# Channels of a layer written out, the second product in two halves over two steps, no empty channel end

## What was changed

The loop over pairs of channels is replaced, on every engine, by the channels written out (the loop over the layers stays). The second product's first half of columns stays at the end of the steps j = 2 and 6, and the second half goes to the end of the steps j = 3 and 7; Et has five buffers instead of four, and VectorE copies the result one step later (at j = 4, and at j = 0 of the next channel; behind the last channel of a layer by itself). In the first channel of a layer the end of the channel before is left out, on all engines, and the spare row with it.

```diff
+ETSLOT = (0, 1, 2, 3, 4, 1, 2, 3)
...
-        Et = sb("Et", P, 4, 2, SCH, HALF)
+        Et = sb("Et", P, TMJ + 1, 2, SCH, HALF)
...
 # tensor engine
-                for piece, n in ((0, TMP), (1, HALF - TMP)):
-                    at = TM0 + piece * WIDE
-                    for k in range(SCH):
-                        for ri in range(2):
-                            for g in range(TMJ):
...
-                                                  Et[:, jg % 4, ri, k, piece * TMP:piece * TMP + n],
+                return products_tm_piece(j, 0, TMP)
+
+            def products_tm_piece(j, piece, n):
+                at = TM0 + piece * WIDE
+                for k in range(SCH):
+                    for ri in range(2):
+                        for g in range(TMJ):
+                            jg = j - TMJ + 1 + g
+                            a = (1 - ri) * B
+                            last = eng.matmul(WR[g * TMCOLS:g * TMCOLS + 2 * B, at:at + n], szT[:, k, jg, a:a + 2 * B],
+                                              Et[:, ETSLOT[jg], ri, k, piece * TMP:piece * TMP + n],
+                                              start=(k == 0 and ri == 0), stop=(k == SCH - 1 and ri == 1))
                 return last
...
-                    if it is not None and (j + 1) % TMJ == TMJ - 1:
-                        products_tm(t + 1, j + 1, it * TMH + (j + 1) // TMJ).then_inc(tm_psum, 1)
+                    if it is not None and j % TMJ == TMJ - 2:
+                        products_tm(t + 1, j + 1, it * TMH + j // TMJ).then_inc(tm_psum, 1)
+                    if it is not None and j % TMJ == TMJ - 1:
+                        products_tm_piece(j, 1, HALF - TMP).then_inc(tm_psum, 1)
...
-                if j == 1:
-                    finish_smears(it, 1 - par)
-                if j == 2:
-                    finish_y(f, 1 - par)
+                if j == 1 and c > 0:
+                    finish_smears(it, 1 - c % 2)
+                if j == 2 and c > 0:
+                    finish_y(it, 1 - c % 2)
...
-                with eng.Fori(0, C // 2) as pair:
-                    even_signal(l * FETCHES + pair + 1)
-                    channel(pair * 2, 0, None)
-                    odd_signal(l * (C // 2) + pair + 1)
-                    channel(pair * 2 + 1, 1, l * FETCHES + pair + 1)
-                even_signal(l * FETCHES + FETCHES)
-                channel(C - 1, 0, None, True)
+                for c in range(C):
+                    it = l * C + c
...
                     for j in range(N):
-                        step(it * N, j, it, it + l, par, fetch, last)
+                        step(it * N, j, it, c, l * FETCHES + c // 2 + 1 if c % 2 == 1 else None, c == C - 1)
...
 # vector engine
-                    if j % TMJ == TMJ - 1:
-                        copy_tm(j // TMJ, it, f)
+                    if j == 0 and c > 0:
+                        copy_tm(1, it - 1)
+                    if j == TMJ:
+                        copy_tm(0, it)
...
+                it = (l + 1) * C
+                eng.wait_ge(tm_psum, past(it * 2 * TMH))
+                copy_tm(1, it - 1)
+                finish_smears(it, 0)
+                finish_x(it, 0, PAIRS - 1, (l + 1) * FETCHES)
```

More of the change, by code:

```diff
@@ L277, in smear_layers, with __init__ @@
         class Tally:
-            def __init__(self, before, per_pair, after):
-                self.before, self.per_pair, self.after, self.n, self.base = before, per_pair, after, 0, 0
+            def __init__(self, per_layer):
+                self.per_layer, self.base, self.n = per_layer, 0, 0
             def layer(self, l):
[L285 to L295, removed]
+                self.base, self.n = self.n + l * self.per_layer, 0
             def end(self):
-                assert self.n == self.after, (self.n, self.after)
+                assert self.n == self.per_layer, (self.n, self.per_layer)
             def next(self):
@@ L346, in _ @@
             for h, rows in enumerate(HALVES):
-                eng.dma_start(xall[rows, 1:1 + PAIRS - h, :],
+                eng.dma_start(xall[rows, 0:PAIRS - h, :],
                               x.rearrange("b i c s -> (b i) c s")[:, h::2, :]).then_inc(consts_loaded, 16)
@@ L379, in _ @@
                     refill(l, 0, l * C)
-                spread_z(l * C, 0)
-                with eng.Fori(0, C // 2) as pair:
[L382 to L386, removed]
+                for c in range(C):
+                    spread_z(l * C + c, 0)
+                    if c < C - 1:
+                        refill(l, c + 1, l * C + c + 1)
             for j in range(N):
@@ L392, in _ @@
                     load(0, 0, j)
-            eng.wait_ge(x_final, past((C + 1) * LAYERS))
+            eng.wait_ge(x_final, past(C * LAYERS))
             for h, rows in enumerate(HALVES):
                 eng.dma_start(out.rearrange("b i c s -> (b i) c s")[:, h::2, :],
-                              xall[rows, 1:1 + PAIRS - h, :]).then_inc(stored, 16)
+                              xall[rows, 0:PAIRS - h, :]).then_inc(stored, 16)
             eng.wait_ge(stored, 32)
@@ L434, in exponentials, with step @@
                 e.then_inc(exp_ready, 1)
-            def step(base, j, fetch=None, f=None, odd_copies=None):
+            def step(base, j, fetch=None, it=None, odd_copies=None):
                 t = base + j
@@ L490, in _ @@
                 eng.activation(mixrow[:, :, :, :], mixrow[:, :, :, :], ACT.Exp, scale=-0.5).then_inc(mix_exp, 1)
[L491 to L495, removed]
+                fetch_sig(l * FETCHES, l * C, 0, 0)
+                fetch_sig(l * FETCHES, l * C, 1, 512)
+                for c in range(C):
+                    it, fetches = l * C + c, l * FETCHES + c // 2 + 1
                     for j in range(N):
[L497 to L502, removed]
+                        step(it * N, j, fetches if c % 2 == 1 else None, it,
+                             fetches if c % 2 == 0 and c < C - 1 else None)
         @block.gpsimd
@@ L564, in spread, with deviations @@
                     return a.unsqueeze(2).to_broadcast([P, G, GE])
-                eng.tensor_tensor(v, by_group(xall[:, pair + 1, :]), spread(mean[:, :]), ALU.subtract).then_inc(centred, 1)
+                eng.tensor_tensor(v, by_group(xall[:, pair, :]), spread(mean[:, :]), ALU.subtract).then_inc(centred, 1)
                 eng.wait_ge(centred, before + 1)
                 eng.tensor_tensor(v, v, spread(rstd[:, :]), ALU.mult).then_inc(xn_ready, 1)
-            def deviations(row, it):
-                eng.wait_ge(gmean_ready, it + 1)
+            def deviations(row, before):
+                eng.wait_ge(gmean_ready, before + 1)
                 v = by_group(scr[:, 0, :])
@@ L575, in deviations, with signal_taken, step @@
                                   ALU.subtract).then_inc(dev_made, 1)
-                eng.wait_ge(dev_made, it + 1)
+                eng.wait_ge(dev_made, before + 1)
                 eng.tensor_tensor(v, v, v, ALU.mult).then_inc(dev_ready, 1)
-            def step(base, j, it=None, f=None, par=None, next_signal=None, row=None, fetches=None, next_pair=None, l=None, before=None):
+            def signal_taken(it, c, j):
+                if j > 3 or c == 0:
+                    return past(it * 2 * TMH)
+                return past(it * 2 * TMH - 2)
+            def step(base, j, it=None, c=None, l=None, next_signal=None):
                 t = base + j
                 if it is not None:
+                    par, row = c % 2, (c - 1) // 2
                     if j < N - 2:
-                        scaled_signal(t + 2, j + 2, sigs[par], past(it * TMH))
+                        scaled_signal(t + 2, j + 2, sigs[par], signal_taken(it, c, j + 2))
                     else:
-                        next_signal(t + 2, j + 2 - N, (it + 1) * TMH)
-                    if j == 1:
-                        finish_sum(f)
+                        next_signal(t + 2, j + 2 - N, signal_taken(it + 1, c + 1, j + 2 - N))
+                    if j == 1 and c > 0:
+                        finish_sum(it)
                     if j > 1:
@@ L594, in step, with channel @@
                 if it is not None:
[L595 to L600, removed]
+                    if j == 1 and par == 1:
+                        normalise(l * FETCHES + c // 2 + 1, c // 2 + 1, l, l * (C // 2) + c // 2)
+                    if j == 4 and c > 0:
+                        deviations(row, l * (C - 1) + c - 1)
+            def channel(l, c, next_signal):
                 it = l * C + c
-                f = it + l
                 for j in range(N):
                     if j == 2:
-                        mix_rows(c, l, f)
-                    step(it * N, j, it, f, par, next_signal, row, fetches, next_pair, l, before)
-                sum_over_j(it * N + N - 1, N - 1, it, par)
+                        mix_rows(c, l, it)
+                    step(it * N, j, it, c, l, next_signal)
+                sum_over_j(it * N + N - 1, N - 1, it, c % 2)
             prologue(step)
```

(122 more changed lines are left out.)

78 lines of the change are left out of this document (38 added, 40 removed).

## What the kernel has to compute

```python
def layer(x, knowledge_mask, polarization, gauss_mean, gauss_std):     # x: (B=8, N=8, C=11, S=384)
    sig = fft(x, axis=-1)
    mask = isoftmax(knowledge_mask, axis=-2)      # softmax(|km|) * exp(1j * angle(km)), km: (N, C, S, S) complex
    prod = sig[:, :, None] * conj(sig)[:, None]
    corr = mean(irfft(prod[..., :half], n=S), axis=-1)
    sm = einsum('bics,jcst->bijct', sig, mask)    # first product
    colA = sig[:, None] * sm
    tm = einsum('bjct,jcst->bjcs', sig, mask)     # second product, with the transposed mask
    colB = sig[:, :, None] * tm[:, None]
    smear = cos(pol) * irfft(colA[..., :half], n=S) + sin(pol) * irfft(colB[..., :half], n=S)
    mix = exp(-0.5 * ((corr - gauss_mean) / gauss_std) ** 2)[..., None]
    return sum(mix * smear + (1 - mix) * x[:, :, None], axis=2) / N

for l in range(4):
    x = x + layer(group_norm(x), *parameters[l])
```

## Baseline

| | |
|---|---|
| time, median of 3 runs | 2720.8 us (2717.53 to 2725.47) |
| profiled execution, its own time | 2733.77 us |
| its span | 2732.0 us |
| mean granted clock of TensorE | 0.963 |
| busy TensorE matmul (PE) / weight load (PEld) | 88% / 83% |
| busy ScalarE (ACT) | 84% |
| busy VectorE (DVE) / GpSimd (POOL) | 79% / 78% |
| one pair of channels (738.80 to 855.90 us) | 117.1 us: PE 105.00, ACT 102.32, POOL 96.18, DVE 93.35 busy |

### Its profile

The page is one execution under the profiler, slowest core; times in us unless marked ns, Lnnn a source line. Parts: engine busy times, 40 slices in busy tenths (PEclk is TensorE's granted clock), DMA queues, the critical chain, the costliest instruction groups (busy, mean ns, idle before and its releaser), DMA issues. The chain is left out here.

```text
span 2732.0 us, 74284 instructions
## 1 busy us (share of the span) xinstructions
PE 2392.8 (88%) x24740; PEld 2269.6 (83%) x24740; DVE 2146.7 (79%) x5629; ACT 2291.7 (84%) x3468; POOL 2142.4 (78%) x1951
## 2 busy tenths in 40 slices
PE   3899899999699989999869898898986988999897
PEld 3888888888688888888868888888886888888897
DVE  5778787788687878878868887787876877878786
ACT  4889898898588888889949888898985988988897
POOL 2779788788487888888848887787884877878886
PEclk8999999999899999999989999999998999999999
DMA  5666666666366666666636666666663666666664
GB/s 185 199 197 217 191 213 209 201 213 202 120 210 189 216 199 204 210 197 213 204 116 210 198 213 199 197 218 196 209 202 121 210 197 204 209 198 214 190 210 149
DMA packets 291946, 536.11 MB, mean 196 GB/s; under 512 B 17128, under 2 KB 153704, under 8 KB 291432
## 3 DMA queue, kind: packets, MB, share of 16 engines
q1 hardware_dynamic: 291560, 531.00, 62.8%
HBM read 495.07 MB, written 35.86 MB: 194 GB/s over the span
## 5 line engine op out<-in xcount | busy, mean ns | idle before, releaser
L513 POOL TENSOR_TENSOR qsum<-squares 128x1152 f32<-128x1152 f32 x357 | 752.2, 2107 | 101.4 <-ACT squares L418 100.5
L418 ACT ACTIVATE squares<-raw 128x2304 f32<-128x2304 f32 x358 | 756.0, 2112 | 2.4 <-POOL qsum L513 2.4
L433 ACT ACTIVATE expT<-expT,negk 128x384 f32<-128x384 f32 x1065 | 644.2, 608 | 103.7 <-DVE negk L911 100.8
L519 POOL TENSOR_TENSOR wT<-wT,expT 128x768 f32<-128x768 f32 x355 | 649.7, 1830 | 78.1 <-ACT expT L433 76.6
L908 DVE CUSTOM_DVE_ANT_0 expT<-QT,wT 128x384 f32<-128x384 f32 x1065 | 533.1, 550 | 92.7 <-ACT wT L427 79.1
L425 ACT ACTIVATE wT<-QT,tiny 128x1152 f32<-128x1152 f32 x356 | 432.8, 1216 | 175.0 <-PE QT L641 173.1
L681 PE MATMUL IS<-En,sig_even 128*128 128x193 f32 x2304 | 460.2, 353 | 119.6 <-DVE prod L951 57.9
L681 PEld LDWEIGHTS IS<-En,sig_even 128*128 128x128 f32 x2304 | 404.3, 203 | 146.7 <-issue 146.7
L641 PE MATMUL QT<-cst,qsum 128*128 128x128 f32 x3204 | 423.3, 279 | 22.1 <-DVE kmax L908 11.9
L427 ACT ACTIVATE wT<-wT 128x1152 f32<-128x1152 f32 x356 | 414.8, 1165 | 11.3
L641 PEld LDWEIGHTS QT<-cst,qsum 128*128 128x128 f32 x3204 | 373.0, 145 | 31.7 <-issue 23.4
(11 more groups left out here) (142 smaller groups left out, 3166.1 us busy)
## 6 DMA issues: line engine op xcount, KB each, us to landing
raw<-L_knowledge_mask SPq DMA_DIRECT2D x358, 1152.0 KB, 7.4
zspread<-z_rows SPq DMA_DIRECT2D x352, 193.0 KB, 3.4
z_rows<-zrow SPq DMA_DIRECT2D x352, 96.5 KB, 3.1
dft<-dft_table SPq DMA_DIRECT2D x1, 1152.0 KB, 16.4
xall<-x SPq DMA_DIRECT2D x1, 576.0 KB
out<-xall SPq DMA_DIRECT2D x1, 576.0 KB, 4.9
cst<-consts_table SPq DMA_DIRECT2D x1, 516.0 KB
xall<-x SPq DMA_DIRECT2D x1, 480.0 KB
```

The costliest lines, as they stand in the source:

```text
L418: eng.activation(squares[:, :, :], raw[:, j % RAW, :, :], ACT.Square).then_inc(squares_ready, 1)
L433: e = eng.activation(a, a, ACT.Exp, bias=negk[:, j % 4, k:k + 1], accum_out=zsum[:, j % 4, k:k + 1])
L513: eng.tensor_tensor(qsum[:, j % 2, :, :], v[:, :, :, 0], v[:, :, :, 1], ALU.add).then_inc(qsum_ready, 1)
L519: eng.tensor_tensor(w[:, 0:2, :], w[:, 0:2, :], e[:, 0:2, :], ALU.mult)
```

## A guess before measuring

The prediction took TensorE to bound the heavy steps and ScalarE, nearly as busy, the light ones. Its terms summed as 2720.8 - 62 - 12 - 18 + 2 = 2631 us, range 2590 to 2675 us.

## Timing with the edit

Run time went down by 4.3%.

The changed kernel takes 2604.5 us (2597.83 to 2613.72, 4 runs) against 2721.8 us in the same comparison: a ratio of 0.9572, 95% interval 0.9533 to 0.9611, so 4.3% or 117 us less. The profiled execution is one of the longer runs, with a span of 2611.9 us and a mean granted clock of 0.977 (0.963 before).

A forecast was written before the change was run, and what follows sets the result against it.

The forecast's parts named there:

- the loop edges: At the 16 back edges of the layers' pair loops, written-out channels return 3.9 us each, 62 us in all.
- the split burst: Half a burst in each of two steps instead of a whole one: 0.2 us saved for each of 88, 18 us.
- What bounds the kernel: Inside a layer TensorE sets the pace in heavy steps, ScalarE in light ones: busy 105.00 and 102.32 of 117.1 us.
- The first channel's empty end: In each layer's first channel, leaving out the previous channel's end, empty there, saves 3 us a layer, 12 us.
- The layers' ends: At each layer's end the last half and its copy stand ahead of the smears: 0.5 us four times, costing 2 us.
- The way to the other side: Straight code stops engines at every channel, 3.14 us at 40 places instead of 16: 2784 us; chance of slower 0.06.

The follow-up runs named there:

- run 13: Not a run label: the words belong to "a run 13 us above its median", the profiled run of the unchanged kernel before, 2733.77 us.

## Review

### Why the prediction was right, and where its steps were off

The main cause of the 117 us is the second product done in halves over two steps. With both halves put back behind one another in the changed kernel, and all else kept, it took 2661.9 us instead of 2604.5 us: 56 us by the ratios, about half of the gain. The next part is the written-out channels, 37 us when made alone. About 24 us are left for the rest of the change: the fifth Et buffer, the later copies and the empty end left out.

The forecast was 2631 us in a range of 2590 to 2675 us, and the time lies in the range, 27 us below the forecast. That it came so near is in part luck: the loop edges were counted 25 us too high and the split burst 38 us too low, and the two errors have opposite signs.

- *What bounds the kernel: TensorE in the heavy steps, ScalarE in the light ones.* The runs bear it out, and it is the mechanism of the gain. With whole bursts the step that holds the burst takes 7.4 to 7.8 us and the one behind it 5.5 to 6.2 us. In the changed kernel with whole bursts put back, the chain of work that ended last goes from the burst and the first product behind it over TensorE's transposed sums to ScalarE, and stays there for 8.7 us (start us, us, what):

```profile
948.30 2.12 PE WR L694 x96
950.42 2.16 PE IS L670 x12
952.75 1.00 PE QT L630 x9
953.77 1.23 ACT wT L409
...
961.27 1.18 ACT wT L411
```

  With halves there is a stretch in which it stays on ScalarE from 1019.60 to 1043.1 us, with 6.2 to 6.7 us from one mask's squares to the next's:

```profile
1018.58 1.00 PE QT L630 x9
...
1021.92 2.09 ACT squares L402
...
1028.58 2.10 ACT squares L402
...
1034.76 2.09 ACT squares L402
...
1041.01 2.12 ACT squares L402
```

  The time is saved in other steps than the forecast looked at. The four steps at and behind the bursts (j = 2, 3, 6 and 7) are levelled and keep their sum, 27.09 us against 26.90 us with whole bursts; the other four fall from 28.51 to 26.94 us, those at j = 4 and 5 to 6.2 us each, which is ScalarE's pace in the stretch above. The Trainium skill, Perfetto Trace Analysis, section Optimization Strategy, says that the most-contended engine may change over time and that interleaving such regimes may improve performance. This trace agrees: with halves the steps j = 2 and 3 take 6.40 and 6.65 us instead of 7.52 and 6.08 us, and the channel 54.04 us instead of 55.41 us.
- *The split burst, 18 us (0.2 us for each of 88 bursts).* This term was mis-sized: it measured 56 us, 0.64 us a burst. The forecast counted from one wait alone, that of TensorE for VectorE's product (67.1 us in all), and took a quarter of it. With whole bursts in the changed kernel TensorE waits for VectorE in four places for 180.3 us together, with halves for 122.0 us, and these 58 us match the 59 us between the spans of the two profiled executions. The largest part was the wait for Et (the transposed mask) ahead of the weights' transposes, 86.9 us against 35.2 us; the product's was only 56.1 against 48.1 us. ScalarE's wait for TensorE's transposed sums fell with it, from 158.0 to 76.2 us. The forecast read one row for a cost that was spread over several. Of the 56 us at most 7 are something else, four stops of TensorE inside whole bursts with nothing to wait for. That the halves help by no longer delaying the way of z (the scaled signal, which TensorE turns and a DMA queue carries to VectorE) was tested and fell: with whole bursts moved behind the turning of z the kernel took 2700.3 us.
- *The loop edges, 62 us (16 times 3.9 us).* Written-out channels alone saved 37 us (30 to 44), 2.3 us an edge (1.9 to 2.7). The term was mis-sized: the return was to lie between the two engines' losses at an edge, 2.61 us of ScalarE and 4.9 us of TensorE, and it lies at the lower one or below. The loss at the edge was read rightly: 49.6 us of stops are gone, and the time lost in slow first products fell from 37.0 to 9.9 us. But TensorE's four waits for VectorE rose by 22.5 us without the edges, so that part of the gain became a new wait, and new stops inside bursts took 6.0 us. The rows of the kernel before also come from a run 13 us above its median: between the two profiled executions lie 58 us, between the medians 37. The coupling is shown: with TensorE alone written out the kernel took 2727.1 us and with all engines but TensorE 2724.3 us, no gain in either; in the first, there are 16 new waits of TensorE for VectorE's maxima, as many as its own stops at the edges had been.
- *The first channel's empty end, 12 us.* Put back into the changed kernel it made 2610.1 us, which is not told apart from 2604.5 us: the best value is 4 us, and the noise leaves room for the 12 us as well as for nothing. What speaks for less is that TensorE spends part of the time elsewhere: its wait for a channel's first product is 14.6 us in all without the end and 7.0 us with it, and in the first channel of all four layers the twelve matmuls behind that wait take 3.1 to 3.9 us instead of 2.2 us. The 2.76 us for the inverse transform, on which the term was built, was also measured at a granted clock of 0.52; 44 of the 48 such transforms in the kernel before take 1.52 us.
- *The layers' ends, 2 us.* The last half-burst and its copy stand ahead of the smears, as forecast. From the last step's first product to the next layer's first product it is 39.7 us in the changed kernel and 38.0 us before, in the mean of the three layer changes: 1.7 us each (0.6 to 2.2) where 0.5 us was counted. Of this, 0.7 us is there already with the channels alone written out (38.7 us), in the mean. The end of the first layer in TensorE's timeline after, the last half-burst and the smears behind its copy:

```profile
674.48 1.19 PE L694 MATMUL WR<-Et,szT 128*16 128x96 f32 x48
676.15 1.15 PE L771 MATMUL IS<-mixB,tmall 128*128 128x128 f32 x8 [0.48 <-DVE tmall L937]
```

- *The way to the other side, stops for code in straight code at every channel (2784 us).* It did not come: TensorE has no stop in the changed kernel any more with nothing to wait for. With whole bursts it came in small, as one stop a layer inside a burst: 6.0 us in four with the channels alone written out, 7.0 us in four with whole bursts put back into the changed kernel.

One part stays open. Written out with whole bursts and the empty end, the kernel took 2682.6 us; with whole bursts, without the end, with five buffers and later copies, 2661.9 us. The empty end's best value is 4 of these 21 us. The two profiled executions don't show the rest: their spans are 2673.9 and 2671.2 us, and an even channel is 55.41 us in both. With the empty end in both, going from whole bursts to halves, five buffers and later copies together is worth 75 us (ratios 0.9864 and 0.9588). Whether the later copy or the fifth buffer makes the 21 us was not tried by itself, nor were the halves in the kernel that keeps its loop.

### What to carry to other kernels

Where engines work in step and the load of one alternates between steps, moving work from its heavy step to its light one can pay although no engine is saturated over the whole; size it by all the waits that the heavy step causes, on both sides, not by one row. A stop that several engines make at the same place may return nothing while one of them keeps it: here it paid only when it was taken out of all five, and then half of what TensorE lost there, because waits on the others grew into the gap. Work left out returns little where the engine then only reaches its next wait sooner.

### What the runs showed of the hardware

The back edge of the loop over pairs (1111 matmul records in one pass on TensorE) cost TensorE and VectorE about 3 us each of standing still, at each of 16 back edges (49.6 and 47.6 us), with nothing to wait for. The Trainium skill, Advanced Engine Details and Errata, section Control Flow Timing, gives about 108 ns for a compare-and-branch; the stop measured here is some thirty times that, so a branch of that length alone doesn't account for it. What fills the 3 us no run here shows. The loop over the layers, which stays, shows the same on VectorE: ahead of the first work of a layer it stops 9.1 us in three in the kernel before and in the changed one. Straight code stopped too: with whole bursts and the channels written out TensorE had one stop of up to 2.1 us in each layer inside a burst (6.0 us in four with nothing else changed, 7.0 us in four in the changed kernel with whole bursts put back), with TensorE alone written out six of up to 3.0 us (8.5 us). The changed kernel has none on TensorE.

TensorE's clock fell not only at the edges. In the kernel before, a first product behind an idle of 1.35 us in the middle of a channel (685.70 us) ran at a granted clock of 0.55 for 3.7 us and took 3.85 us; with whole bursts at j = 3 and 7, 27 first products took over 2.4 us, 23 of them behind a wait for VectorE's product. A third stretch shows that the fall need not come right behind the idle time: in the kernel before TensorE stood still for 1.28 us until 751.68 us, worked for 2.02 of the next 2.1 us at a granted clock of 1.00, and from 753.80 us was granted 0.52 for 2.6 us. The Trainium skill, TensorE: Matmul & The Clock Gate, section Part 1: The HAM clock gate, says that the slow level is the default and that activity releases it; the rows agree in that the three slow stretches shown by their granted clock (0.54, 0.55 and 0.52) follow idle time, the last one after 2.1 us of work.
